# Query and key projections of the token kernel go through a full-width copy in SBUF

### Which function is being tuned?

```python
def _L0_attn_ref(x, Wq, Wk, Wv, Wo, bo, gamma, beta):
    K, H = (64, 8)
    b, s, d = x.shape
    q = (x @ Wq).reshape(b, s, H, K)
    k = (x @ Wk).reshape(b, s, H, K)
    v = (x @ Wv).reshape(b, s, H, D)
    scores = jnp.einsum('bqhk,bshk->hbqs', q, k) / np.sqrt(K)
    scores = jnp.where(scores == 0, -1000000000.0, scores)
    att = jax.nn.softmax(scores, axis=-1)
    o = jnp.einsum('hbqs,bshd->bqhd', att, v).reshape(b, s, H * D) @ Wo + bo
    ...
h = concatenate([tokens(x), txt], axis=1)
h = h + attention(layernorm(h)); h = h + experts(layernorm(h))
```

### What does the change do?

ScalarE copies the whole of Q, 128 partitions, to a new double buffer in SBUF (kept_q, kept_k) in one instruction, and that copy releases Q. From there GpSimd makes the high parts of the even heads and DVE those of the odd heads; DVE makes all low parts. The high parts of the odd heads now lie on partitions 64 to 127 and their low parts on 0 to 63. GpSimd's routing operations are placed by step of the loop (head by head), with its new copies among them. The key chunks get the same treatment as the queries; the keys of batch 0 keep the old way.

```diff
...
     given = [0] * 4
     for n, (fill, region) in enumerate(fills):
         FILL[fill] = (n, region, LAST_IN[region])
-        given[region] += fill[0] != "queries"
+        given[region] += 1
         GIVEN[fill] = given[region]
         LAST_IN[region] = fill
         if fill[0] in ("values", "half"):
             VALUES_FREE[fill[1]] = [*given]
     LAST_BEFORE = [[fill for fill, region in BEFORE if region == s][-1] for s in (SLOT0, SLOT1)]
     CHUNKS = (0, FIRST), (FIRST, SP)
+    CHUNK_AT = {}
+    for n, (fill, region) in enumerate(fills):
+        if fill[0] == "chunk":
+            CHUNK_AT[fill[1:]] = len(CHUNK_AT)
     assert H // 2 == NX
 
     STATS, POWER, SCALE, RESIDUAL, STATS3, POWER3 = 2, 3, 4, 5, 6, 7
...
         WvT = V[:, 0:H * D]
         WvS = V[:, H * D:2 * H * D]
         WoS = V[:, 2 * H * D:3 * H * D].rearrange("p (h d) -> p h d", h=H)
+        kept_q = sb("kept_q", [P, 2, H // 2 * P])
+        kept_k = sb("kept_k", [P, 2, FIRST])
         rmax = sb("rmax", [P, 2])
         prob = sb("prob", [P, 2, S])
         ones, before = prob[:, 0, 0:P], prob[:, 0, P:2 * P]
...
                 act.wait_ge(filled, n + 1)
                 nc.scalar.activation(KHL[b % 2][0:K, h, :], regions[region][half, AT:AT + SP], ACT.Copy)                    .then_inc(kh_done, 1)
 
-            def key_chunk_high(b, pair, c):
+            def keep_key_chunk(b, pair, c):
                 n, region, _ = FILL["chunk", b, pair, c]
-                a, z = CHUNKS[c]
+                m = CHUNK_AT[b, pair, c]
+                width = CHUNKS[c][1] - CHUNKS[c][0]
                 act.wait_ge(filled, n + 1)
-                if b >= 2:
-                    act.wait_ge(scored, (b - 1) * STEPS)
-                for h in (2 * pair, 2 * pair + 1):
-                    half = slice(h % 2 * K, h % 2 * K + K)
-                    nc.scalar.activation(KHL[b % 2][0:K, h, a:z], regions[region][half, 0:z - a], ACT.Copy)                        .then_inc(kh_done, 1)
-
-            def query_high(r, par):
+                if m >= 2:
+                    act.wait_ge(kc_lo, 2 * (m - 1))
+                nc.scalar.activation(kept_k[:, m % 2, 0:width], regions[region][:, 0:width], ACT.Copy)\
+                    .then_inc(free[region], 1)
+
+            def keep_queries(r):
                 n, region, _ = FILL["queries", r]
                 act.wait_ge(filled, n + 1)
                 if r >= 2:
-                    act.wait_ge(scored, (r - 1) * H)
-                    act.wait_ge(q_crossed, 32 * (r - 1))
-                nc.scalar.activation(QS[0:K, r % 2, par::2, :],
-                                     regions[region][K * par:K * par + K, 0:H // 2 * P].rearrange("p (i m) -> p i m", m=P),
-                                     ACT.Copy).then_inc(q_hi, 1)
+                    act.wait_ge(q_lo, 2 * (r - 1))
+                nc.scalar.activation(kept_q[:, r % 2, :], regions[region][:, 0:H // 2 * P], ACT.Copy)\
+                    .then_inc(free[region], 1)
 
             def values(b, t):
                 n, region, _ = FILL["values", b, t]
...
 
             for h in range(H):
                 key_high(0, h)
-            query_high(0, 0)
-            query_high(0, 1)
+            keep_queries(0)
             values(0, 0)
             for t in range(2, NT):
                 half_values(0, t, 0)
...
                 evacuate(i)
                 kind, *of = FILL_AT.get(i, ("none",))
                 if kind == "queries":
-                    query_high(*of, 0)
-                    query_high(*of, 1)
+                    keep_queries(*of)
                 if kind == "chunk":
-                    key_chunk_high(*of)
+                    keep_key_chunk(*of)
                 if kind == "half":
                     half_values(*of)
                 route(i)
...
                     in_=row_stage[:, t, :], in_offset=None, bounds_check=BLANK - 1, oob_is_err=False)\
                     .then_inc(rows_out[t], 16)
 
+            def query_even_high(r):
+                _, region, _ = FILL["queries", r]
+                pool.wait_ge(free[region], GIVEN["queries", r])
+                if r >= 2:
+                    pool.wait_ge(scored, (r - 1) * H)
+                    pool.wait_ge(q_crossed, 32 * (r - 1))
+                nc.gpsimd.tensor_copy(QS[0:K, r % 2, 0::2, :],
+                                      kept_q[0:K, r % 2, :].rearrange("p (i m) -> p i m", m=P)).then_inc(q_hi, 1)
+
+            def key_chunk_even_high(b, pair, c):
+                _, region, _ = FILL["chunk", b, pair, c]
+                a, z = CHUNKS[c]
+                m = CHUNK_AT[b, pair, c]
+                pool.wait_ge(free[region], GIVEN["chunk", b, pair, c])
+                if b >= 2:
+                    pool.wait_ge(scored, (b - 1) * STEPS)
+                nc.gpsimd.tensor_copy(KHL[b % 2][0:K, 2 * pair, a:z], kept_k[0:K, m % 2, 0:z - a]).then_inc(kc_hi, 1)
+
+            def route(i):
+                if due(i, POWER):
+                    power(0, tile(i, POWER))
+                if due(i, POWER3):
+                    power(1, tile(i, POWER3))
+                    third_normalisation(tile(i, POWER3))
+                    stage_rows(tile(i, POWER3))
+                if due(i, NEGATE):
+                    mark_largest(tile(i, NEGATE))
+                if due(i, HIGHEST):
+                    choose_expert(tile(i, HIGHEST))
+                if due(i, RANK):
+                    places_by_expert(tile(i, RANK))
+                if due(i, FIND):
+                    scatter_rows(tile(i, FIND))
+
             pool.wait_ge(consts_ready, 4)
+            query_even_high(0)
             base(0)
             base(1)
-            for r in range(TILES + 1):
-                if r + 2 < TILES:
-                    base(r + 2)
-                if r < TILES:
+            for i in range(END):
+                r, h = divmod(i, H)
+                if r < TILES and h == 1:
                     add_beta(r)
-                    power(0, r)
-                if r >= 1:
-                    mark_largest(r - 1)
-                    choose_expert(r - 1)
-                if r < TILES:
-                    power(1, r)
-                    third_normalisation(r)
-                    stage_rows(r)
-                if r >= 1:
-                    places_by_expert(r - 1)
-                    scatter_rows(r - 1)
+                    if r + 2 < TILES:
+                        base(r + 2)
+                kind, *of = FILL_AT.get(i - 1, ("none",))
+                if kind == "queries":
+                    query_even_high(*of)
+                if kind == "chunk":
+                    key_chunk_even_high(*of)
+                route(i)
             load_tiles(pool, POOL_LOADS, pool_rows_in)
             for i, s, _ in expert_tiles(pool):
 
...
 
 
 
+            def query_odd_high(r):
+                _, region, _ = FILL["queries", r]
+                dve.wait_ge(free[region], GIVEN["queries", r])
+                if r >= 2:
+                    dve.wait_ge(scored, (r - 1) * H)
+                    dve.wait_ge(q_crossed, 32 * (r - 1))
+                nc.vector.tensor_copy(QS[K:2 * K, r % 2, 1::2, :],
+                                      kept_q[K:2 * K, r % 2, :].rearrange("p (i m) -> p i m", m=P)).then_inc(q_odd_hi, 1)
+
             def query_low(r, par):
-                n, region, _ = FILL["queries", r]
-                dve.wait_ge(q_hi, 2 * r + par + 1)
-                if r >= 2 and par == 0:
-                    dve.wait_ge(q_crossed, 32 * (r - 1))
+                dve.wait_ge((q_hi, q_odd_hi)[par], r + 1)
                 nc.vector.tensor_tensor(
-                    QS[K:2 * K, r % 2, par::2, :],
-                    regions[region][K * par:K * par + K, 0:H // 2 * P].rearrange("p (i m) -> p i m", m=P),
-                    QS[0:K, r % 2, par::2, :].bitcast(F32), ALU.subtract).then_inc(q_lo, 1)
+                    QS[K - K * par:2 * K - K * par, r % 2, par::2, :],
+                    kept_q[K * par:K * par + K, r % 2, :].rearrange("p (i m) -> p i m", m=P),
+                    QS[K * par:K * par + K, r % 2, par::2, :].bitcast(F32), ALU.subtract).then_inc(q_lo, 1)
 
             def key_low(b, h):
                 _, region, _ = FILL["keys", b, h // 2]
...
                 if h % 2 == 1:
                     last.then_inc(free[region], 1)
 
-            def key_chunk_low(b, pair, c):
+            def key_chunk_odd_high(b, pair, c):
                 _, region, _ = FILL["chunk", b, pair, c]
                 a, z = CHUNKS[c]
-                for h in (2 * pair, 2 * pair + 1):
-                    half = slice(h % 2 * K, h % 2 * K + K)
-                    dve.wait_ge(kh_done, H + (b - 1) * 2 * H + 4 * pair + 2 * c + h % 2 + 1)
-                    last = nc.vector.tensor_tensor(KHL[b % 2][K:2 * K, h, a:z], regions[region][half, 0:z - a],
-                                                   KHL[b % 2][0:K, h, a:z].bitcast(F32), ALU.subtract)
-                last.then_inc(free[region], 1)
```

(30 more changed lines are left out.)

### Where does the old version spend its time?

One profiled execution on the slowest core, in us unless ns is written; L12 is line 12 of the kernel. 1 busy time (PEld: TensorE's weight loads), 2 busy tenths in 40 slices (PEclk: granted clock), 3 DMA queues, 4 the chain that ended last, 5 costly groups with the idle time before them and its releaser, 6 DMA issues. The chain is left out here.

```text
span 627.8 us, 13177 instructions
## 1 busy us (share of the span) xinstructions
PE 554.1 (88%) x4058; PEld 504.5 (80%) x4059; DVE 436.1 (69%) x1258; ACT 360.6 (57%) x852; POOL 172.1 (27%) x396
## 2 busy tenths in 40 slices
PE   4896799999999999999999999999999996187883
PEld 3894388898889898888989889889999895087773
DVE  2423587877878887887797797778878784354662
ACT  3104367676676676675667667666666663154551
POOL 3101000023133223223323313313332334522333
PEclk9558899999999999999999999999999999587998
DMA  9809699210111011011011011011001100030000
GB/s 260 175 12 289 149 275 275 60 34 6 35 39 23 18 39 25 14 39 35 6 39 39 2 37 39 3 39 39 18 24 37 39 6 6 23 94 26 18 22 10
DMA packets 38299, 37.18 MB, mean 59 GB/s; under 512 B 2966, under 2 KB 32384, under 8 KB 38109
## 3 DMA queue, kind: packets, MB, share of 16 engines
q1 hardware_dynamic: 33820, 32.07, 20.8%
q0 software_dynamic: 1728, 3.02, 1.6%
q10 hardware_dynamic: 2688, 1.32, 0.9%
HBM read 12.90 MB, written 13.60 MB: 42 GB/s over the span
## 5 line engine op out<-in xcount | busy, mean ns | idle before, releaser
L1159 PE MATMUL O<-V,stage 128*128 128x128 f32 (+1 forms) x1600 | 205.3, 275 | 4.0 <-DVE y_row L830 2.9
L1159 PEld LDWEIGHTS O<-V,stage 128*128 128x128 f32 (+1 forms) x1600 | 191.2, 192 | 5.4 <-issue 4.1
L457 ACT ACTIVATE stage<-PT 128x640 f32<-128x640 f32 x160 | 112.3, 702 | 79.8 <-PE PT L1145 78.9
L449 ACT ACTIVATE prob<-stage,rmax 128x577 f32<-128x577 f32 x160 | 124.3, 777 | 8.2 <-DVE rmax L812 6.3
L805 DVE TENSOR_SCALAR stage<-SL 128x577 f32<-128x577 f32 x160 | 119.8, 749 | 4.3 <-PE SL L1134 4.0
L812 DVE CUSTOM_DVE_ANT_0 stage<-SL,stage 128x577 f32<-128x577 f32 x160 | 120.7, 754 | 1.1
L1145 PE MATMUL PT<-ident,prob 128*128 128x128 f32 (+1 forms) x800 | 115.0, 274 | 0.3 <-ACT stage L457 0.3
L830 DVE SCALAR_TENSOR_TENSOR y_row<-O,rden,y_row 128x128 f32<-128x128 f32 x160 | 56.1, 351 | 81.7 <-PE O L1159 76.7
L1134 PE MATMUL SL<-KHL,QS 128*128 128x290 f32 x320 | 104.9, 342 | 4.6 <-issue 4.2
L1145 PEld LDWEIGHTS PT<-ident,prob 128*128 128x128 f32 (+1 forms) x800 | 93.8, 142 | 12.0 <-issue 8.8
L1134 PE MATMUL SL<-KHL,QX 128*128 128x290 f32 x320 | 90.8, 298 | 0.0
(11 more groups left out here) (162 smaller groups left out, 689.0 us busy)
## 6 DMA issues: line engine op xcount, KB each, us to landing
QX<-QS SPq DMA_DIRECT2D x40, 256.0 KB, 3.8
rows_by_expert<-blank SPq DMA_DIRECT2D x8, 1254.0 KB, 13.6
stage<-in_x_dram SPq DMA_DIRECT2D x12, 196.0 KB
stage<-in_L_ffn_W_dram SPq DMA_DIRECT2D x1, 2048.0 KB, 8.8
stage<-in_L_tok_W_dram SPq DMA_DIRECT2D x1, 1176.0 KB, 5.5
V<-rows_by_expert SPq DMA_DIRECT2D x17, 66.0 KB, 1.8
h_row<-in_txt_dram ACTq DMA_DIRECT2D x4, 256.0 KB, 13.3
V<-in_L_attn_Wv_dram SPq DMA_DIRECT2D x1, 512.0 KB, 6.6
```

The lines of the kernel that those rows point to most:

```text
L449: nc.scalar.activation(prob[:, g % 2, :], score[:, g % 2, :], ACT.Exp, bias=rmax[:, g % 2:g % 2 + 1], scale=-1.0, accum_out=den[:, g % 4:g ...
L457: nc.scalar.activation(pT[:, g % 2, :], PTf[:, 0:NT * P], ACT.Copy).then_inc(pt_evac, 1)
L1159: last = nc.tensor.matmul(O[:, 0:D], pT[0:n, g % 2, t * P:(t + 1) * P], Vt[b % 2][0:n, t, h * D:(h + 1) * D], start=(t == 0), stop=(t == NX))
```

### How long did it take before?

| what | before |
|---|---|
| time, median of 3 runs | 626.26 us |
| profiled execution: time; span | 629.72 us; 627.8 us |
| TensorE busy | 554.1 us (88%) |
| DVE busy | 436.1 us (69%) |
| ScalarE busy | 360.6 us (57%) |
| GpSimd busy | 172.1 us (27%) |
| 200 to 300 us: TensorE, DVE, ScalarE, GpSimd busy | 96.29, 80.89, 66.78, 27.71 us |
| granted TensorE clock, 200 to 300 us | 1.00 |

### What was expected?

TensorE and DVE were both taken as limits: DVE's path grows 0.9 to 1.4 us per tile, less 0.6 to 0.9 idle and 0.2 returned, net 0.1 to 0.5, times 12, likeliest 3 us; 629.3 us, range 622.5 to 635.5.

### What happened to the run time?

The edit cost 0.93% of the run time.

The changed kernel takes 631.79 us (median of 4 runs, 631.65 to 631.86), against 626.09 us for the kernel before in the same comparison: ratio 1.0093, 95% interval 1.0076 to 1.0110, so 5.7 us slower.

A forecast was written before the change was run, and what follows sets the result against it.

The forecast's parts named there:

- slower likelier than not: Whole kernel: chance 0.57 of slower, 0.17 of within 0.2%, 0.26 of faster by over 0.2%.
- DVE is a second limit beside TensorE: In 12 of 20 tiles, those making next queries and two key chunks, both engines were said to be at their limit.
- The casts' length: DVE's added copies per tile: 512 columns at least 0.43 us, two key chunks 0.24 us each, 0.9 us together.
- Waiting for GpSimd: DVE waits for GpSimd's even half, up to 1.14 us for 512 columns; this may add 0.2 to 0.5 us.
- The last batch has slack and shows nothing: Last batch, without key chunks: DVE has slack there, so the change was to show no effect.
- Stalls removed give back some 0.2 us per tile: Tiles with key chunks: TensorE's removed waits for Q return some 0.2 us, as most gain is lost waiting for DVE's maximum.
- the maximum's time (203.83 us): In the tile shown, DVE's maximum ends at 203.83; the next scores start 0.14 us later.
- The net over tiles with key chunks: Slowdown of 0.1 to 0.5 us per tile, times 12: 1 to 6 us, likeliest 3 us.
- 0.9 to 1.4: Growth of DVE's path per tile with key chunks, in us, from added copies and waiting for GpSimd.
- 0.6 to 0.9 us of idle time: Part of DVE's longer path per tile said to fall into its short idle times and steps where TensorE limits.
- The way to a faster kernel: If DVE's added casts fit wholly into its idle time, up to 10.3 us gain, ending near 619 us.

### Why was the prediction right in sign and range, and where its steps missed?

The forecast was 629.3 us in a range of 622.5 to 635.5, slower likelier than not; measured were 631.79 us, 5.7 us more than the kernel before where about 3 were forecast.

**The main cause.** DVE makes the high parts of the odd heads in the changed kernel: 44 casts, 18.8 us, in a queue that already decides when the PSUM bank O and the score slots come free. With these casts moved to ScalarE and all else kept, the kernel took 621.29 us, 10.5 us less. The 5.7 us are what is left of this cost after what the rest of the change gives, 5.2 us against the kernel before, and that gain hangs on the early release of Q: without it, and without casts on DVE, the kernel took 632.04 us.

**DVE is a second limit beside TensorE: right.** The argument was that DVE had hardly a pause between its query subtractions and the maximum that the next scores need. In the changed kernel TensorE's 10.3 us of waits for Q (110 to 520 us) are gone, and its other waits for DVE have grown from 3.1 to 15.7 us, nearly all for the addition of the head, which stands behind the casts and empties O. The prediction had named the maximum alone as what TensorE would wait for. That wait grew too, but in small pieces: 8.9 us at the weight loads of the scores, where 1.5 stood, never more than 0.4 at a time, and 0.5 us at the matmuls.

**The casts' length: right for most, too low for some.** Forecast were 0.43 us for the 512 columns and 0.24 for a key chunk; measured were 0.42 us alone and 0.31. But 7 of the 20 query casts took 0.76 to 0.79 us and one 0.61, those that overlapped most of a GpSimd cast. Waiting for GpSimd was forecast at 0.2 to 0.5 us per tile, with up to 1.14 us for its cast of 512 columns. That cast took 0.61 us, and the cost came as the stretching instead; the wait itself showed only with DVE's casts gone (5.4 us in 15 times). With the even half taken from GpSimd and given to ScalarE all 20 took 0.42 us, and the kernel 630.13 us, 1.7 us less.

The Trainium skill ("SBUF — State Buffer", section "Who interferes with whom") has it that a DVE cast that uses both its SBUF ports and a GpSimd instruction exclude each other for the whole instruction. The trace agrees in direction: GpSimd's cast kept its 0.61 us and DVE's, begun 0.12 us later, ended 0.29 us after it. A cast that had to do all of its work behind GpSimd's would end 0.42 us after it, so some 0.13 us of it went on beside GpSimd's.

**"The last batch has slack and shows nothing": wrong.** This step cost most of the difference between 3 and 5.7 us. Three tiles there lost 1.7 us (61.80 and 63.50 us), one of them going from 20.48 to 21.28 us, with TensorE's wait before the product with the values up from 0.69 to 1.49 us. DVE's mean load there says nothing of the step in which 1.41 us of subtractions already stood ahead of the head's addition. Not all of it is the cast's length on DVE: the same three tiles lost 0.8 us with DVE's casts moved to ScalarE, where DVE stood for GpSimd's cast, and 1.05 us with GpSimd's casts moved there instead. Another 1.3 us were lost ahead of the first tile's statistics, which the forecast had left out. Their cause is open: that mark lay at 111.24 us before and 112.50 after, and at 112.80 in the kernel whose queries had no cast on DVE.

**"Stalls removed give back some 0.2 us per tile": undersized.** The reasoning took the maximum's time (203.83 us) as fixed, but it depended in part on the stall: TensorE's late fill made its product with the values late, and DVE then stood 0.45 us for it. With no cast on DVE, a tile with key chunks took 22.91 us against 23.39 before, 0.48 us less, and the kernel 5.2 us less. With the fills alone made to wait for the subtractions again, that kernel took 632.04 us, 10.8 us more.

**The net over tiles with key chunks: in the range, by luck in part.** 0.1 to 0.5 us each, about 3 us in all 12, was the forecast. Eleven of them lost 2.15 us together, about 0.2 us each. Three more tiles before the last batch, in which DVE handles no key chunks, lost 0.28 us each, and the forecast had nothing for them; three of the waits for Q, 1.8 of its 10.3 us, stood between queries and values, where no key chunk follows. Inside a tile two errors, a gain and a cost both taken too small, partly cancelled: the gain was 0.48 us and not 0.2, and the casts put 0.62 us on top (22.91 to 23.53 us), where 0.9 to 1.4 less 0.6 to 0.9 us of idle time leaves 0.3 to 0.5. The 0.6 to 0.9 us had no row behind them; and the terms as they stand add up to -0.2 to 0.6 us per tile, wider than the 0.1 to 0.5 that was drawn from them.

**The way to a faster kernel** was put as the casts fitting into DVE's idle time, with up to 10.3 us of gain and an end near 619 us; 626.3 less 10.3 is 616. With DVE's casts gone altogether the kernel took 621.29 us, a gain of 5.2 us: removed waits for Q came back in part as waits for the addition, 9.7 us in that kernel.

**GpSimd's routing in order of heads** was not tried by itself. In the kernel with the casts on ScalarE it was kept, and that kernel was 5.2 us faster than the one before, so it isn't what made the change slower as a whole. It has a price all the same: in a tile of the kernel with the casts on ScalarE and the late release, GpSimd's cast began at 202.74 us, 1.65 us after ScalarE's copy had ended, behind an indirect DMA and two additions. That price may be a part of the 5.9 us by which this kernel lay above the one before; whether another order of GpSimd's work would give more is open.

### What carries over to other kernels?

Releasing a shared PSUM region earlier pays only if the work that is put in its place doesn't queue ahead of another release: look at what the busiest engine does next after the new instruction, and whether TensorE waits for that (here the emptying of O). A low mean load is no room; read the one step in which the new work falls. And what an instruction costs depends on what else holds the same stretch, and on what stands behind it: nearly the same casts cost 3.1 us in the kernel before, behind the subtractions that release Q and with TensorE waiting for Q already, 10.5 us with the early release, and 647.60 - 632.04 = 15.6 us ahead of the subtractions with the late one.

### What did the runs show of the hardware?

A DVE cast of 64 x 512 from float32 to float32r within SBUF took 0.42 us, and 0.76 to 0.79 us where a GpSimd cast of 0.61 us began some 0.12 us ahead of it; GpSimd's cast was not lengthened (0.60 to 0.62 us). The 15 of DVE's 20 casts that took longer than 0.42 us all ended 0.28 to 0.30 us after GpSimd's, however far into it they began; two others, which began 0.06 and 0.09 us before its end, took their 0.42 us.

DVE's subtraction of 64 x 512 took the same from two SBUF operands (693 ns) as with one of them in PSUM (690 ns), so the copy to SBUF made nothing on DVE cheaper. With both operands in SBUF it can be held up by GpSimd: at 66.05 us, in the kernel with the odd casts on ScalarE, one subtraction beside three additions of GpSimd took 1.76 us, where the longest took 0.70 us with one operand in PSUM.
